# A new order of the work inside a Mamba batch: softplus parts joined on TensorE, projection in the y banks at the front, next batch's z at the end, a ninth read-out on GpSimd

## Chip, cores and metric

One core of a Trainium2 chip. The metric is the device time of one execution in microseconds (us), the median of three runs.

## What is computed

Eight sequences of 512 rows and 256 columns go through four layers, each followed by a residual and a layer norm: a Mamba block, a mixture of eight experts (top one), a second Mamba block, and a feed-forward layer whose weights are folded butterflies. The change touches the Mamba blocks alone:

```python
xz = x @ in_proj_w.T;  x_ssm, z = split(xz)
xc = silu(causal_conv(x_ssm, width 4) + conv_b)          # "u" in the kernel
dt_r, Bv, Cv = split(xc @ x_proj_w.T)
dt = softplus(dt_r @ dt_proj_w.T + dt_proj_b)            # "delta"
dA = exp(dt * A);  dBx = dt * Bv * xc                    # 16 states a channel
h[t] = dA[t] * h[t-1] + dBx[t];  y[t] = sum(h[t] * Cv[t]) + xc[t] * D
out = (y * silu(z)) @ out_proj_w.T                       # then x = norm(x + out)
```

## The kernel before

**Batch and steps.** A batch g is one sequence in one of the two Mamba layers; there are eight to a layer (b = 0 to 7), sixteen in all. Its 512 channels are four chunks c of 128, and a batch has 32 steps s: a chunk takes eight, of which the first four have the state pair j = 0 and the others j = 1. One step handles 32 channels by 4 state groups on the 128 partitions, and two states side by side: tiles of 128 x 1024.

**A step on each engine.** ScalarE (ACT) writes the decays exp(delta x A) into `ring`, a pair of double banks in PSUM (`decays`, L823 and L825). GpSimd (POOL) makes `dbu`, du times B, in SBUF, six buffers deep (`input_terms`, L579). VectorE (DVE) runs the scan over both (L1395), and multiplies the states by C into `prod`, eight slots deep (`read_out`, L1405). If `by_pool(t)` holds, which is so for every fourth step (s = 1, 5, 9, ...), the scan's result goes into the dbu buffer and GpSimd multiplies it (L591), in its own step s + 5. Then ring's half is free after the scan. Decays of step s wait until step s - 2 has given its half back. TensorE adds the products of four steps, and for a chunk's first group the skip term, into the y bank c % 2 (`state_sum`, L1153 and L1157); group n of a batch, steps 4n to 4n + 3, stands at its step 4n + 5. A product slot is free again when its group is summed.

**Work around the steps.** Each engine executes a fixed program, and tables (`PE_AT`, `ACT_AT`, `DVE_AT`, `POOL_AT`, L263 to L271) say behind which step each other piece stands. The pieces of the next batch, g + 1: transposes of x (`pre_T`), the x half of the input projection (`pre_X`), the convolution as 16 small matmuls a chunk (`conv`), a Silu over all of u (`pre_u`), `pre_xdbl`, and dt (`pre_dt`), with ScalarE's copies out of the two pj banks (`take_x`, `take_conv`, `take_dt`: two activations, Abs and Relu). Softplus is relu(v) + ln(1 + exp(-|v|)): `delta_exp`, `delta_ln` over all four chunks. `input_chunk` on GpSimd adds the two parts and multiplies by u; SyncE then stores the two tiles to HBM and loads them back spread over the partitions (`store_chunk`, `spread_chunk`), behind rows of B and C in one queue. The pieces of the batch itself: z (`gate_Z`, `take_z`), its Silu (`gate_z`, in the same step as `pre_u`). The pieces of the batch before: `gate` for the last chunk, the output projection (`project`), `residual`, `norm_stats`, on GpSimd `norm_power`, on ScalarE `normalise`. In the first Mamba layer the logits of the experts' gate for batch b - 2 (`gate_T`, `gate_columns`, `gate_logits`) use y bank 1; in the second, batches b = 0 to 3 also gather, add and normalise an expert's rows (`add_expert`, L1630). Exp, Silu and Ln need different activation tables, so a change from one to another shows as ACT_TABLE_LOAD.

Of the kernel before, what the change touches and what calls it, by code (L numbers as in the profile page):

```python
# [16 lines left out]
def build(nc, hbm, out):  # L17
# [25 lines left out]
    with ctx:  # L43
# [49 lines left out]
        POOL_READ = (1,)  # L93
# [103 lines left out]
        delta_ready, du_ready = sem("delta_ready"), sem("du_ready")  # L197
        dd_stored = [sem(f"dd_stored{c}") for c in range(C)]
# [53 lines left out]
        def is_last(b):  # L252
# [21 lines left out]
        for b in range(B):  # L274
            NORMS += [("expert", 0, b + EARLY)] if b + EARLY < B else []
            NORMS += [("mamba", 1, b - 1)] if b else []
# [5 lines left out]
        def by_pool(t):  # L282
            return t % Q in POOL_READ

# [225 lines left out]
        def _(pool):  # L510
# [83 lines left out]
            def mamba(lay):  # L594
                if lay == 0:
                    make_taps(0)
                for b in range(B):
                    g = b + lay * B
                    for s in range(STEPS):
                        for c in range(C):  # L600
                            if s == POOL_AT["delta"][c]:
                                if c == 0:
                                    if b < B - 1:
                                        input_chunk(g + 1, 0)
                                elif b:
                                    input_chunk(g, c)
# [4 lines left out]
                        if b and s == POOL_AT["norm"]:  # L611
# [105 lines left out]
        def _(act):  # L717
# [75 lines left out]

            def take_z(g, c):
# [54 lines left out]
            def mamba(lay):  # L849
# [23 lines left out]
                for b in range(B):  # L873
                    g = b + lay * B
                    for s in range(STEPS):
                        decays(g, s)
                        for c in range(C):
                            if s == ACT_AT["z"][c]:
                                take_z(g, c)
                        if s == ACT_AT["u"]:  # L880
                            gate_z(g)
                        if b < B - 1:
                            for k in range(K):
                                if s == ACT_AT["xT"][k]:
                                    pre_xT(g + 1, k)
                            for c in range(C):
                                if s == ACT_AT["x"][c]:
                                    take_x(g + 1, c)
                            for c in range(C):
                                if s == ACT_AT["conv"][c]:  # L890
                                    take_conv(g + 1, c)
                            if s == ACT_AT["u"]:
                                pre_u(g + 1)
                            if s == ACT_AT["xdbl"]:
                                pre_xdbl(g + 1, R)
                            for c in range(C):
                                if s == ACT_AT["dt"][c]:
                                    take_dt(g + 1, c)
                            if s == ACT_AT["exp"]:
                                delta_exp(g + 1)  # L900
                            if s == ACT_AT["ln"]:
                                delta_ln(g + 1)
                        if b and s == ACT_AT["norm"]:
                            normalise(b - 1, norm_no("mamba", lay, b - 1))
                        if not lay and b >= 2:
                            for k in range(K):
                                if s == ACT_AT["gate"][k]:
                                    gate_columns(b - 2, k, y[:, 1, :])
                            if s == ACT_AT["gate"][K]:
# [827 lines left out]
```

## Time and profile before

| what | value |
|---|---|
| median of 3 runs | 2575.17 us (2574.07 to 2576.87) |
| the profiled execution's own time | 2576.33 us |
| its span, first to last instruction | 2574.6 us |
| granted TensorE clock, mean | 0.836 |
| DVE, POOL, PE, ACT busy | 1900.3, 1876.5, 1826.8, 1316.5 us |
| first Mamba layer, experts, second Mamba layer, last layer | about 0 to 938, to 1412, to 2320, to 2575 us |

The span is a little shorter than the time, as launch and end lie outside. A busy share is an average over stages with different limits; within a Mamba layer the batches repeat, so one batch can be read in place of sixteen. The idle time before an instruction stands in square brackets, with what ended it. The clock is given as a share of 2.4 GHz: 1.0 or 0.5.

### The profile page before, as it was taken

Reading aid. Unit: us, or ns where it says so; the run is one execution under the profiler, and the core shown is the slowest. Engines: PE = TensorE matmul, PEld = TensorE weight load, DVE = VectorE, ACT = ScalarE, POOL = GpSimd, SP = SyncE. Lnnn points to the kernel's source line nnn. Section 1 sums busy time; section 2 is a strip of 40 time slices with the busy share of each in tenths; the row PEclk is TensorE's granted clock in tenths of the full one; section 3 lists DMA queues with packets and bytes.
Section 4 is the critical chain, followed back from the end, with each engine's and each line's share of the span. In section 5 each row is a group of like instructions: output and inputs, shape, how many; then the busy total and the mean of one; then the engine's idle time right before and its main releaser. Section 6 shows DMA issues by size and latency. Waiting matters only on the chain. (4 is left out here: it accounts for less than half of the span.)

```text
span 2574.6 us, 27712 instructions
## 1 busy us (share of the span) xinstructions
PE 1826.8 (71%) x8664; PEld 878.7 (34%) x8664; DVE 1900.3 (74%) x1495; ACT 1316.5 (51%) x2458; POOL 1876.5 (73%) x1018
## 2 busy tenths in 40 slices
PE   6756767678675443999996657575675767349997
PEld 2112222222222122888882111221222222015665
DVE  4999999999999962000035999999999999992222
ACT  5756667575666511222233565665757667442221
POOL 3999999999999927870004989999999999980000
PEclk9887978888787666999997868788787888769999
DMA  6564544535455335876534444536354543512000
GB/s 175 169 156 108 128 98 104 148 96 125 102 122 128 68 89 187 309 258 201 187 118 124 98 108 99 132 82 156 82 125 101 130 123 93 138 41 78 33 33 25
DMA packets 193376, 313.89 MB, mean 122 GB/s; under 512 B 32081, under 2 KB 83665, under 8 KB 190946
## 3 DMA queue, kind: packets, MB, share of 16 engines
q1 hardware_dynamic: 187010, 285.09, 42.8%
q0 software_dynamic: 6240, 27.27, 3.0%
q8 instruction: 61, 1.00, 0.2%
q14 instruction: 65, 0.53, 0.1%
HBM read 251.99 MB, written 56.10 MB: 120 GB/s over the span
## 5 line engine op out<-in xcount | busy, mean ns | idle before, releaser
L579 POOL TENSOR_TENSOR dbu<-du_rep,rows_bc 128x1024 f32<-128x1024 f32 x512 | 1194.2, 2361 | 97.9 <-DVE du_rep L1449 45.0
L1395 DVE TENSOR_TENSOR_SCAN ring<-ring,dbu 128x1024 f32<-128x1024 f32 x384 | 876.5, 2282 | 9.9 <-ACT ring L825 9.7
L825 ACT ACTIVATE ring<-delta_rep,a_neg 128x512 f32<-128x512 f32 (+1 forms) x1024 | 658.2, 674 | 0.8
L1405 DVE TENSOR_TENSOR prod<-ring,rows_bc 128x1024 f32<-128x1024 f32 x384 | 469.9, 1224 | 13.2
L1157 PE MATMUL y<-prod,stack 128*32 128x512 f32 x2048 | 347.4, 812 | 175.6 <-POOL prod L591 94.1
L823 ACT ACTIVATE ring<-zero_col 128x1 f32<-128x1 f32 x512 | 87.6, 171 | 597.6 <-DVE prod L1405 543.4
L591 POOL TENSOR_TENSOR prod<-dbu,rows_bc 128x1024 f32<-128x1024 f32 x128 | 302.1, 2361 | 25.1 <-DVE dbu L1395 25.1
L1395 DVE TENSOR_TENSOR_SCAN dbu<-ring,dbu 128x1024 f32<-128x1024 f32 x128 | 291.8, 2280 | 32.5 <-ACT ring L825 29.5
L1153 PE MATMUL y<-u,skip 32*32 32x512 f32 x512 | 103.5, 891 | 266.3 <-DVE prod L1405 246.7
L1603 DVE TENSOR_TENSOR yt<-pj,b 128x512 f32<-128x512 f32 x23 | 15.9, 691 | 330.0 <-PE pj L1288 330.0
L1157 PEld LDWEIGHTS y<-prod,stack 128*32 128x32 f32 x2048 | 67.0, 134 | 436.2 <-issue 312.0
L534 POOL TENSOR_SCALAR ve<-mv 128x4 f32<-128x4 f32 x32 | 7.3, 229 | 270.7 <-DVE mv L1458 269.5
L1088 PE MATMUL pj<-xs,taps 32*32 32x509 f32 (+3 forms) x1792 | 200.7, 590 | 5.4 <-ACT xs L757 5.4
L657 POOL DMA_INDIRECT yg<-y_sorted,dest x32 | 31.9, 998 | 217.4 <-DMA y_sorted<-yt 208.9
L1288 PE MATMUL pj<-w,hid 128*128 128x256 f32 x736 | 162.7, 379 | 0.0
L1114 PE MATMUL pj<-xT,w_in 128*128 128x512 f32 x256 | 130.7, 657 | 30.2 <-ACT yz L797 30.2
L1288 PEld LDWEIGHTS pj<-w,hid 128*128 128x128 f32 x736 | 138.1, 190 | 17.9
L1104 PE MATMUL pj<-xd_row,w_dt 16*128 16x512 f32 (+1 forms) x112 | 86.0, 907 | 79.5 <-ACT delta L783 52.1
L1077 PE MATMUL pj<-xT,w_in 128*128 128x512 f32 x224 | 115.9, 665 | 28.6 <-ACT xT L721 28.6
L1668 DVE TENSOR_TENSOR x<-x,pj 128x512 f32 x16 | 11.0, 687 | 162.6 <-PE pj L1367 162.6
L936 ACT ACTIVATE hid<-ring,b 128x256 f32<-128x256 f32 x92 | 38.6, 471 | 168.4 <-PE ring L1275 168.4
L1153 PEld LDWEIGHTS y<-u,skip 32*32 32x32 f32 x512 | 11.8, 123 | 323.5 <-DVE prod L1405 276.7
(194 smaller groups left out, 2625.6 us busy)
## 6 DMA issues: line engine op xcount, KB each, us to landing
delta_rep<-chunk_scratch SPq DMA_DIRECT2D x248, 256.0 KB, 4.6
du_rep<-chunk_scratch SPq DMA_DIRECT2D x248, 256.0 KB, 7.5
w<-in_W SPq DMA_DIRECT2D x46, 1024.0 KB, 5.7
rows_bc<-xdbl_scratch SPq DMA_DIRECT2D x256, 128.0 KB, 2.9
chunk_scratch<-delta SPq DMA_DIRECT2D x62, 256.0 KB, 2.1
chunk_scratch<-du SPq DMA_DIRECT2D x62, 256.0 KB, 2.3
bf_w<-in_up_w POOLq DMA_DIRECT2D x7, 1024.0 KB, 7.0
bf_w<-in_down_w POOLq DMA_DIRECT2D x7, 1024.0 KB, 8.2
```

The lines of the kernel that those rows point to most:

```text
L579: nc.gpsimd.tensor_tensor(out=dbu[:, t % DBU, :, :], in0=du_rep[:, c % 2, i:i + 1, :].broadcast_to([P, 2, L]), in1=rows_bc[:, 0, 2 * j:2 * ...
L591: nc.gpsimd.tensor_tensor(out=prod[:, t % PRODS, :, :], in0=dbu[:, t % DBU, :, :], in1=rows_bc[:, 1, 2 * j:2 * j + 2, :], op=ALU.mult).the ...
L823: nc.scalar.activation(ring[:, s % 2, 1, 0:1], zero_col[:, :], ACT.Copy)
L825: a = nc.scalar.activation(ring[:, s % 2, i, i:L], delta_rep[:, c % 2, q, i:L], ACT.Exp, scale=a_neg[:, c, q, 2 * j + i:2 * j + i + 1])
L1077: i = nc.tensor.matmul(pj[:, c % 2, :], w_in[:, k, c * P:(c + 1) * P], xT[:, k, :], start=(k == 0), stop=(k == K - 1))
L1088: i = nc.tensor.matmul(pj[rows, c % 2, k:L], taps[rows, c, PAD - k, :], xs[rows, c % 2, 0:L - k], start=(k == 0), stop=(k == PAD), tile_po ...
L1114: i = nc.tensor.matmul(pj[:, c % 2, :], w_in[:, k, DI + c * P:DI + (c + 1) * P], xT[:, k, :], start=(k == 0), stop=(k == K - 1))
L1153: nc.tensor.matmul(y[rows, c % 2, :], skip[rows, c, :], half(u, g)[rows, c, :], start=True, stop=False, tile_position=(DL * q, DL * q))
L1157: m = nc.tensor.matmul(y[DL * q:DL * (q + 1), c % 2, :], stack[:, :], prod[:, (Q * n + q) % PRODS, i, :], start=False, stop=(j == PAIRS - ...
L1288: m = nc.tensor.matmul(banks[6 + s][:, r * D:(r + 1) * D], hid[:, f, r * P:(r + 1) * P], w2[:, s, f, :], start=(f == 0), stop=(f == FB - 1))
L1395: nc.vector.tensor_tensor_scan(out=term if by_pool(t) else decay, data0=decay, data1=term, initial=0.0, op0=ALU.mult, op1=ALU.add).then_in ...
L1405: nc.vector.tensor_tensor(out=prod[:, s % PRODS, :, :], in0=ring[:, s % 2, :, :], in1=rows_bc[:, 1, 2 * j:2 * j + 2, :], op=ALU.mult).then ...
```

## The change

- `delta` is no longer relu part plus ln part by a GpSimd add. TensorE multiplies both by the identity into a pj bank (`join_delta`), ScalarE copies the sum back (`take_delta`), and GpSimd only multiplies by u. All batches but the first of each layer are made so.
- The output projection of the batch before goes from steps 21 and 23 to step 4, and into the y banks (`out_bank`) in place of pj; state_sum(g, 0), put at step 7, waits for the first residual, the third group for the second. The residuals stand at VectorE's steps 6 and 7.
- z of the next batch is projected at steps 26 to 29, and not at the front of its own batch.
- `POOL_READ_TOO = (15,)`: GpSimd makes the read-out of step 15 as well, nine of 32.
- The tables have one form for a layer's first batch and one for the others: both Silus at step 14 (16 before), dt taken at 18 and 19 (20, 21), Exp and Ln at 20 and 21 (22, 23), normalise at 19 in the first Mamba layer and 13 in the second (31), statistics at 14 and 8 (26), gates at 16, 20, 27 and 3 (18, 20, 27, 3), the expert's rows at 14 (15).
- In the first Mamba layer the gate logits of batch 6 move from behind the loop into the last batch.

```diff
-        POOL_READ = (1,)
+        POOL_READ, POOL_READ_TOO = (1,), (15,)
-        PE_AT = dict(Z=(0, 0, 2, 2), T=(4, 4), X=(6, 6, 11, 11), conv=(8, 9, 13, 14), xdbl=17, dt=(18, 18, 19, 19),
-                     out=(21, 21, 23, 23))
-        ACT_AT = dict(z=(2, 2, 4, 4), xT=(6, 6), x=(8, 8, 13, 13), conv=(10, 11, 15, 16), u=16, xdbl=18,
-                      dt=(20, 20, 21, 21), exp=22, ln=23, norm=31)
-        DVE_AT = dict(gate=(18, 20, 27, 3), res=(23, 25), stats=26, expert=15)
-        POOL_AT = dict(delta=(28, 1, 8, 15), norm=31, gather=5, expert=21)
-        ACT_AT["expert"] = 24
+        PE_FIRST = dict(Z=(0, 0, 2, 2), T=(4, 4), X=(6, 6, 11, 11), conv=(8, 9, 13, 14), xdbl=17, dt=(18, 18, 19, 19),
+                        delta=(24, 24, 26, 26), Z_next=(28, 28, 30, 30))
+        PE_LATER = dict(T=(0, 0), X=(2, 2, 9, 10), out=(4, 4, 4, 4), sum=7, conv=(6, 7, 11, 12), gate=(8, 9, 11), xdbl=15,
+                        dt=(17, 17, 18, 18), delta=(22, 22, 24, 24), Z_next=(26, 26, 28, 28), gate_last=(20, 20, 22))
+        ACT_FIRST = dict(z=(2, 2, 4, 4), xT=(6, 6), x=(8, 8, 13, 13), conv=(10, 11, 15, 16), u=16, xdbl=18,
+                         dt=(20, 20, 21, 21), exp=22, ln=23, delta=(25, 25, 27, 27), z_next=(29, 29, 31, 31), expert=22)
+        ACT_LATER = dict(xT=(1, 1), x=(4, 4, 11, 11), conv=(8, 9, 13, 14), gate=(9, 10, 13), u=14, xdbl=16,
+                         dt=(18, 18, 19, 19), exp=20, ln=21, delta=(23, 23, 25, 25), z_next=(27, 27, 29, 29),
+                         norm=(19, 13), expert=22, gate_last=(21, 21, 23))
+        DVE_AT = dict(gate=(16, 20, 27, 3), first_gate=18, res=(6, 7), stats=(14, 8), expert=14)
+        POOL_AT = dict(delta=(28, 31, 1, 5), first_delta=30, norm=(21, 15), gather=5, expert=21)
...
-        PE_AT["gate"], ACT_AT["gate"] = (5, 7, 10), (6, 8, 12)
...
         def by_pool(t):
-            return t % Q in POOL_READ
+            return t % Q in POOL_READ or t % STEPS in POOL_READ_TOO
...
+        def out_bank(g, j):
+
+            return (pj if g % B == B - 1 else y)[:, j, :]
...
             def input_chunk(g, c):
 
-                pool.wait_ge(ln_ready, g + 1)
+                pool.wait_ge(delta_made, later_chunks(g, c))
                 pool.wait_ge(u_ready, g + 1)
-                nc.gpsimd.tensor_tensor(out=delta[:, c, :], in0=delta[:, c, :], in1=du[:, c, :],
-                                        op=ALU.add).then_inc(delta_ready, 1)
-                pool.wait_ge(delta_ready, C * g + c + 1)
                 nc.gpsimd.tensor_tensor(out=du[:, c, :], in0=delta[:, c, :], in1=half(u, g)[:, c, :],
                                         op=ALU.mult).then_inc(du_ready, 1)
...
+            def take_delta(g, c):
+
+                act.wait_ge(delta_ps, later_chunks(g, c))
+                nc.scalar.activation(delta[:, c, :], pj[:, c % 2, :], ACT.Copy).then_inc(delta_made, 1)
...
+            def join_delta(g, c):
+
+                pe.wait_ge(ln_ready, g + 1)
+                if c >= 2:
+                    pe.wait_ge(delta_made, later_chunks(g, c - 2))
+                for k, t in enumerate((delta, du)):
+                    m = nc.tensor.matmul(pj[:, c % 2, :], ident[:, :], t[:, c, :], start=(k == 0), stop=(k == 1))
+                m.then_inc(delta_ps, 1)
...
             def gate_Z(g, c):
-                if c < 2:
+                if c >= 2:
+                    pe.wait_ge(z_sb, C * g + c - 1)
+                elif g % B:
+                    pe.wait_ge(delta_made, later_chunks(g, C - 1))
+                else:
                     pe.wait_ge(dt_sb, C * (g + 1))
-                    ge(pe, res_done, 2 * (g - 1))
-                else:
-                    pe.wait_ge(z_sb, C * g + c - 1)
...
             def project(g, i):
 
                 pe.wait_ge(y_free, C * (g + 1))
-                b = g % B
-                if b == B - 1:
-                    ge(pe, res_done, 2 * g)
-                elif b == B - 2:
-                    pe.wait_ge(z_sb, C * (g + 2))
-                else:
-                    pe.wait_ge(dt_sb, C * (g + 3))
                 for c in range(C):
-                    m = nc.tensor.matmul(pj[:, i // 2, (i % 2) * D:(i % 2 + 1) * D],
+                    m = nc.tensor.matmul(out_bank(g, i // 2)[:, (i % 2) * D:(i % 2 + 1) * D],
...
+                    if c < 2 and g % B:
+                        pe.wait_ge(res_done, 2 * (g - 1) + c + 1)
...
-                        t = STEPS * g + s - SUM_LAG - Q + 1
-                        if t >= STEPS * lay * B and t % Q == 0:
-                            state_sum(t // STEPS, t % STEPS // Q)
+                        at = PE_LATER if b else PE_FIRST
+                        r = s - SUM_LAG - Q + 1
+                        if r % Q == 0 and (r > 0 or b and r < 0 or not b and r == 0):
+                            state_sum(g if r >= 0 else g - 1, r % STEPS // Q)
+                        if b and s == at["sum"]:
+                            state_sum(g, 0)
```

## Rows read from the trace of the kernel before

**Rows 1.** Windows view: length, PE, PEld, DVE, ACT, POOL busy, clock, DMA, GB/s.

```profile
485.60:595.10 109.50, 78.23 (x400) 27.65 (x400) 105.23 (x72) 72.59 (x134) 105.30 (x53) 0.83 0.48 116
```

**Rows 2.** Timeline of DVE: start, duration, line, tiles, idle before; steps 17, 18, 24, 26.

```profile
433.58 2.29 DVE L1395 TENSOR_TENSOR_SCAN dbu<-ring,dbu 128x1024 f32<-128x1024 f32 x1 [3.00 <-ACT ring L825]
435.79 2.27 DVE L1395 TENSOR_TENSOR_SCAN ring<-ring,dbu 128x1024 f32<-128x1024 f32 x1
...
439.24 0.68 DVE L1412 TENSOR_TENSOR yz<-y,yz 128x512 f32<-128x512 f32 x1
439.83 2.29 DVE L1395 TENSOR_TENSOR_SCAN ring<-ring,dbu 128x1024 f32<-128x1024 f32 x1
...
457.55 2.30 DVE L1395 TENSOR_TENSOR_SCAN ring<-ring,dbu 128x1024 f32<-128x1024 f32 x1 [0.41 <-ACT ring L825]
...
467.27 1.40 DVE L1454 BATCH_NORM_STATS2 stats<-x 128x6 f32<-128x256 f32 x4
...
469.00 2.27 DVE L1395 TENSOR_TENSOR_SCAN ring<-ring,dbu 128x1024 f32<-128x1024 f32 x1
...
543.03 2.29 DVE L1395 TENSOR_TENSOR_SCAN dbu<-ring,dbu 128x1024 f32<-128x1024 f32 x1 [3.00 <-POOL dbu L579]
```

**Rows 3.** Timeline of ACT, steps 16 to 24 of the same batch, and its normalise.

```profile
425.16 1.28 ACT L801 ACT_TABLE_LOAD   x1
...
430.95 1.28 ACT L825 ACT_TABLE_LOAD   x1
432.25 1.30 ACT L825 ACTIVATE ring<-delta_rep,a_neg 128x512 f32<-128x512 f32 x2
...
440.75 0.67 ACT L782 ACTIVATE du<-pj,chan 128x512 f32<-128x512 f32 x1
...
441.89 0.68 ACT L782 ACTIVATE du<-pj,chan 128x512 f32<-128x512 f32 x1
...
447.14 0.17 ACT L823 ACTIVATE ring<-zero_col 128x1 f32<-128x1 f32 x1
...
456.22 1.30 ACT L825 ACTIVATE ring<-delta_rep,a_neg 128x512 f32<-128x512 f32 x2
...
480.21 2.06 ACT L833 ACTIVATE x<-x,shift,rstd 128x256 f32<-128x256 f32 x4
```

**Rows 4.** Groups by line of the whole run: busy us, mean ns, idle before.

```profile
L1405 DVE TENSOR_TENSOR prod<-ring,rows_bc 128x1024 f32<-128x1024 f32 x384 | 469.9, 1224 | 13.2
L591 POOL TENSOR_TENSOR prod<-dbu,rows_bc 128x1024 f32<-128x1024 f32 x128 | 302.1, 2361 | 25.1 <-DVE dbu L1395 25.1
...
L546 POOL TENSOR_TENSOR delta<-delta,du 128x512 f32<-128x512 f32 x56 | 71.5, 1276 | 4.1 <-ACT du L792 4.1
```

**Rows 5.** Timeline of POOL, its step 8 of the same batch.

```profile
393.70 6.97 POOL L579 TENSOR_TENSOR dbu<-du_rep,rows_bc 128x1024 f32<-128x1024 f32 x3 [1.98 <-DMA du_rep<-chunk_scratch]
```

**Rows 6.** Timeline of DVE, a batch with an expert, after step 15.

```profile
1582.58 8.78 DVE L1630 SCALAR_TENSOR_TENSOR x<-yg,w_top,x 128x256 f32<-128x256 f32 x4
```

**Rows 7.** Timeline of PE in the first of these batches.

```profile
401.17 3.63 PE L1088 MATMUL pj<-xs,taps 32*32 32x512 f32 x32
...
415.56 1.06 PE L1153 MATMUL y<-u,skip 32*32 32x512 f32 x8
416.55 1.92 PE L1157 MATMUL y<-prod,stack 128*32 128x512 f32 x16
...
442.13 3.75 PE L1104 MATMUL pj<-xd_row,w_dt 16*128 16x512 f32 x4 [4.72 <-ACT delta L783]
...
447.67 3.64 PE L1157 MATMUL y<-prod,stack 128*32 128x512 f32 x16
451.24 7.17 PE L1129 MATMUL pj<-w_out,yz 128*128 128x256 f32 x32
```

**Rows 8.** Windows view around the projection; columns as in rows 1.

```profile
451.30:458.40 7.10, 7.10 (x38) 5.99 (x40) 6.62 (x6) 7.05 (x10) 6.85 (x5) 1.00 0.20 74
437.70:451.20 13.50, 9.07 (x28) 1.90 (x28) 13.40 (x10) 11.46 (x21) 13.36 (x7) 0.50 0.01 2
```

More of the change, by code:

```diff
@@ L610, in mamba @@
                             read_out(t)
-                        if b and s == POOL_AT["norm"]:
+                        if b and s == POOL_AT["norm"][lay]:
                             norm_power(norm_no("mamba", lay, b - 1), True)
@@ L876, in mamba @@
                         decays(g, s)
+                        at = ACT_LATER if b else ACT_FIRST
                         for c in range(C):
-                            if s == ACT_AT["z"][c]:
+                            if not b and s == at["z"][c]:
                                 take_z(g, c)
-                        if s == ACT_AT["u"]:
+                        if s == at["u"]:
                             gate_z(g)
@@ L906, in mamba @@
                             for k in range(K):
-                                if s == ACT_AT["gate"][k]:
+                                if s == at["gate"][k]:
                                     gate_columns(b - 2, k, y[:, 1, :])
-                            if s == ACT_AT["gate"][K]:
+                            if s == at["gate"][K]:
                                 gate_out(b - 2, y[:, 1, :])
-                        if lay and s == ACT_AT["expert"] and b + EARLY < B:
+                        if not lay and b == B - 1:
+                            for k in range(K):
+                                if s == at["gate_last"][k]:
+                                    gate_columns(b - 1, k, pj[:, k, :])
+                            if s == at["gate_last"][K]:
+                                gate_out(b - 1, pj[:, 0, :])
+                        if lay and s == at["expert"] and b + EARLY < B:
                             normalise(b + EARLY, norm_no("expert", 0, b + EARLY))
                 if not lay:
-                    for b in (B - 2, B - 1):
-                        for k in range(K):
-                            gate_columns(b, k, y[:, 0, :] if b < B - 1 else pj[:, k, :])
-                        gate_out(b, y[:, b % 2, :])
+                    for k in range(K):
+                        gate_columns(B - 1, k, pj[:, k, :])
+                    gate_out(B - 1, y[:, 1, :])
             def experts():
@@ L1205, in mamba @@
                             for k in range(K):
-                                if s == PE_AT["T"][k]:
+                                if s == at["T"][k]:
                                     pre_T(g + 1, k)
                             for c in range(C):
-                                if s == PE_AT["X"][c]:
+                                if s == at["X"][c]:
                                     pre_X(g + 1, c)
                             for c in range(C):
-                                if s == PE_AT["conv"][c]:
+                                if s == at["conv"][c]:
                                     conv(g + 1, c)
-                            if s == PE_AT["xdbl"]:
+                            if s == at["xdbl"]:
                                 pre_xdbl(g + 1, R)
                             for c in range(C):
-                                if s == PE_AT["dt"][c]:
+                                if s == at["dt"][c]:
                                     pre_dt(g + 1, R, c)
+                            for c in range(C):
+                                if s == at["delta"][c]:
+                                    join_delta(g + 1, c)
+                            for c in range(C):
+                                if s == at["Z_next"][c]:
+                                    gate_Z(g + 1, c)
                         if b:
                             for i in range(TT):
-                                if s == PE_AT["out"][i]:
+                                if s == at["out"][i]:
                                     project(g - 1, i)
@@ L1224, in mamba @@
                             for k in range(K):
-                                if s == PE_AT["gate"][k]:
-                                    pe.wait_ge(y_free, C * g)
+                                if s == at["gate"][k]:
+                                    pe.wait_ge(res_done, 2 * g)
                                     gate_T(b - 2, k, y[:, 1, :])
-                            if s == PE_AT["gate"][K]:
+                            if s == at["gate"][K]:
                                 gate_logits(b - 2, y[:, 1, :])
-                if not lay:
-                    pe.wait_ge(y_free, C * g + C - 1)
-                    gate_T(B - 2, 0, y[:, 0, :])
+                        if not lay and b == B - 1:
+                            for k in range(K):
+                                if s == at["gate_last"][k]:
+                                    gate_T(b - 1, k, pj[:, k, :])
+                            if s == at["gate_last"][K]:
+                                gate_logits(b - 1, pj[:, 0, :])
                 state_sum(g, GROUPS - 1)
                 if not lay:
-                    gate_T(B - 2, 1, y[:, 0, :])
+                    pe.wait_ge(lg_sb, B - 1)
                 for i in range(TT):
```

53 lines of the change are left out of this document (30 added, 23 removed).

## The prediction

> **What bounds the kernel now.** I read the page for the busy shares, then one batch on each engine in the timelines, because the two Mamba layers repeat a batch of 32 steps sixteen times. VectorE (DVE) works 105.2 us of a 109.5 us stretch, one batch long, and GpSimd (POOL) 105.3; ScalarE (ACT) 72.6 and TensorE 78.2 [rows 1]. A share does not say which wait ends last, so I went step by step through VectorE [rows 2]. A step takes 3.46 us, scan and read-out (435.79 to 439.24), or 2.2 us if GpSimd does the read-out (433.58 to 435.79). A gate adds 0.60 us (to 439.83). VectorE waits only twice in the batch: 3.00 us before step 17 and 0.41 us before step 24. The wait before step 17 comes back one batch later (543.03 less 433.58 is 109.45 us, the batch's length). Without the two waits a batch is 109.45 - 3.41 = 106.04 us.
>
> Both waits are ScalarE's. It makes the decays of step s only when step s-2 is done with its half of ring, so it can be about one step ahead. Before step 17 it ran two 2048-column Silus, a take_conv and two table loads between two decays: from the end of decays(16), just before 425.16, to that of decays(17), 432.25 + 1.30, 8.4 us [rows 3]. Decays themselves take 1.5 us from their release, so that is 1.5 + 8.4 = 9.9 us, in which VectorE had steps 15 and 16, 6.9 us: 9.9 - 6.9 = 3.0, the wait shown. This sum, which gives back what was measured, is the tool for the rest. So VectorE with ScalarE's two jams sets the time; GpSimd is 2 us behind it (below).
>
> **Ninth read-out to GpSimd.** VectorE's step 15 shrinks from 3.46 to 2.2: -1.26 us in each of 16 batches, -20.2 us. GpSimd loses four adds of 1.28 us and gets one read-out of 2.36 us a batch [rows 4]: 2.7 us less. Its work without idle is 32 terms and 8 read-outs at 2.31 to 2.54 us start to start, eight chunk operations and the norm, 107.9 us; after, 105.1 us. It is not the bound unless all of ScalarE's jams go. The Trainium skill (GPSIMD Engine Reference, 4.1 Engine selection) says that elementwise work belongs on VectorE, GpSimd being about 2 times slower; the trace agrees, 2.36 against 1.22 us. By that rule alone the move would cost GpSimd 1.1 us more than VectorE gains; the four adds that leave pay for it.
>
> **The Silu jam, moved from step 16 to 14.** The same 8.4 us now stand between decays(14) and decays(15), 9.95 us from the end of step 12. VectorE has step 13, which is a GpSimd step and short, and step 14: 2.2 + 3.46 = 5.65 us. In layer 0 the norm statistics are put behind step 14 and fill 1.73 us (467.27 to 469.00 [rows 2]). The wait is 9.95 - 7.4 = 2.6 us for 3.0. In layer 1 the statistics stand at step 8, and ScalarE's normalise (2.06 us [rows 3]) at step 13 delays decays(14) by 0.7: 5.0 us for 3.0. The ninth read-out's step comes behind the jam, so it does not deepen it. In the four layer-1 batches that add an expert, the 8.8 us of adds [rows 6] stand at this place, before and after, and hide it. In layer 0's first batch the jam stays at 16, behind a step 15 that is now short: 4.3 for 3.0. In the two last batches there is one Silu: about -0.5 and +1.4. Sum: 6 x -0.4, 3 x 2.0, +1.3, +0.9 = +5.8 us.
>
> The Trainium skill (ScalarE: Activation LUTs, What ACT_TABLE_LOAD costs) gives about 2.66 us a switch with its drain. The trace has 1.28 us and the next activation right behind [rows 3]. By the page the layer-0 wait would be 2 x 1.38 longer, 5.4 us; I go by the row.
>
> **The Exp and Ln jam, moved from 20-23 to 18-21.** From decays(22) to the end of decays(24) ScalarE took 10.3 us [rows 3]: two decays, Exp, Ln, two loads. Now, counted from the end of step 16: decays(18) ends at 1.5, two take_dt (1.15 us each) at 3.8, decays(19) at 5.2, the other two at 7.55, then the same 10.3 ends decays(22) at 17.9. VectorE wants it after a gate, 17, 18, 19, 20, a gate and 21: 0.6 + 2.2 + 3 x 3.46 + 0.6 + 2.2 = 15.95. Wait 1.95 for 0.41, +1.5. In layer 0 the normalise is put at step 19, inside this chain (before, at 31, where ScalarE was idle): +2.06 more, 4.0 for 0.4. Sum: 6 x 3.6 + 6 x 1.5 = +30.6 us.
>
> **dt queued behind the ninth read-out.** TensorE's projection of dt for steps 18 and 19 stands behind state_sum(3), which needs all products of steps 12 to 15. Product 15 is now made by GpSimd, in its own step 20: after scan 15 (2.3) and 2.36 us, 4.85 us after VectorE starts step 15. ScalarE wants dt(0) at 7.15. Behind its take_dt are queued decays(19) and all of the jam above, so lateness adds to it in full. A state_sum of 16 instructions takes 1.92 us at clock 1.0 and 3.64 at 0.5; two dt chunks took 3.75 at half clock, so I count 1.9 a chunk there and 0.95 at full clock [rows 7, 8]: ready at 7.9 or at 10.4, the second chunk 0.7 later than wanted. Late by 0.7 to 3.9 us. TensorE would have been idle some 5 us before; around the 4.7 us of idle that end at 442.13 the granted clock was 0.5, that is 1.2 GHz and not 2.4, for 13.5 us [rows 7, 8], which speaks for the upper end; that the state_sum comes first and is itself heavy work speaks for less. I take the middle, 2.3 us in 12 batches: +27.6 us.
>
> **Projection at the front.** It may start only after gate 3 of the batch before, 13.3 us into the batch. At full clock it takes 7.17 us [rows 7, 8], to 20.6; conv(0) 3.6, state_sum(0) with its skip 1.06 + 1.92 less their overlap, 2.9, conv(1) 3.6: 30.6 us [rows 7]. ScalarE stands at take_conv(1) in step 9, ahead of decays(10); in layer 0 the gate columns follow there and in step 10, each behind a transpose of 0.7 us. Decays(10) are ready at 33.4 where VectorE wants them at 32.55, and step 11 loses as much again: 1.7 us, 0.2 in the batch without gate. The residuals (steps 6, 7) wait for nothing. If the start of the projection runs at half clock, likely after the idle 4 to 5 us before it, 1 to 3.5 us are added; I take 1.4: 5 x 3.1 + 1.5 = +17 us in layer 0. In layer 1 no gate columns, and the statistics at step 8 give 1.73 us of cover: nothing, but about 1.5 a batch if that cover is gone.
>
> **Costed at nothing.** The joins are four products of 512 columns one after the other for a chunk, no more than the 1.92 us of a state_sum, whose 16 run four at a time [rows 7]. They run while VectorE has steps 22 to 25, and their four copies (no longer than a take_dt's half, 0.6 us) in ScalarE steps that have 2 us free; at half clock throughout they would cost 1.6 us a batch. The z of the next batch leaves the front and goes to steps 26 to 29, where TensorE had nothing but two state sums. The multiply for chunk 1 comes earlier, but its DMA stands behind rows that wait for VectorE's step 31, so GpSimd gets it as early in the batch as before (in the trace its wait for it, 2.0 us, ends at 393.70 [rows 5]).
>
> **Sum.** -20.2 + 5.8 + 30.6 + 27.6 + 17 = +60.8 us on the profiled execution's 2576.3; its time is 1.2 above the median, so 2636. Layer-0 batches would be near 116 us for 109.45.
>
> **Rivals.**
> (1) Forecast, chance 0.5: 2636.
> (2) TensorE keeps its clock. Then dt is late by 0.7 and the front costs 1.7: -20.2 + 5.8 + 30.6 + 8.4 + 8.7 = +33, so 2608. For it: more matmuls (join) keep TensorE busy. Against: the idle stretches stand just where it counts. 0.22.
> (3) The y banks become the neck. If the projection runs wholly at half clock (14.3 us), state_sum(0) ends at about 36 us, VectorE's read-out of step 8 (29.2), which needs its product slot, waits some 6 us in 12 batches, 3.5 of them beyond what the front already costs: 2636 + 12 x 3.5 = 2678. 0.12.
> (4) Faster: ScalarE does keep pace, and a batch falls to GpSimd's 105.1. From decays(14) to decays(22) it has 32.7 us of work plus 2.5 of ring waits, VectorE 29.0; this must fall below 29, for instance by starting decays earlier than I take them. Nine plain batches x -4.35, seven others x -1.3: -48, so 2527. For it: all of the -1.26 is sure, and both fillings (statistics, gates) were at hand. Against: the same sum reproduces both waits of before. 0.12.
> (5) The terms just cancel: 0.04.
>
> **Numbers.** Faster by over 0.2% (about what a measurement of this kernel tells from no change) 0.12, within it 0.04, slower 0.84. The range 2590 to 2665 leaves out (4), (5) and most of (3).
>
> **What would show it.** VectorE's waits: before step 15 about 2.6 us in layer 0 and 5 in layer 1; before steps 19, 20 and 22 together 5 to 8; before 10 and 11 in layer 0 2 to 4. TensorE's state_sum(3) released by GpSimd's product, at clock 0.5. A layer-0 batch of 112 to 118 us. Wrong would be a batch under 109 us, ScalarE idle between steps 18 and 22, or take_dt not waiting for TensorE.

## The result and the profile after

The changed kernel takes **2642.48 us** (median of 4, 2641.81 to 2645.82) against 2576.02 us (2574.07 to 2578.22, 4 runs) of the kernel before, run on the same chip: ratio **1.0259**, 95% interval 1.0245 to 1.0273. It is 66 us slower; forecast was 2636. The profiled execution took 2645.8 us with a span of 2643.6, 69.0 more than the 2574.6 of before.

The page of the changed kernel first: busy times, then groups of part 5 (busy us, mean ns, idle before and its releaser).

```profile
PE 1921.6 (73%) x8888; PEld 937.7 (35%) x8888; DVE 1881.7 (71%) x1479; ACT 1343.9 (51%) x2514; POOL 1842.9 (70%) x978
...
L1436 DVE TENSOR_TENSOR_SCAN ring<-ring,dbu 128x1024 f32<-128x1024 f32 x368 | 840.8, 2285 | 91.5 <-ACT ring L838 90.6
...
L1436 DVE TENSOR_TENSOR_SCAN dbu<-ring,dbu 128x1024 f32<-128x1024 f32 x144 | 328.1, 2279 | 36.0 <-ACT ring L838 36.0
```

VectorE works 18.6 us less than before (1900.3), GpSimd 33.6 less (1876.5); both have become idle. Nearly all of VectorE's idle time ahead of a scan, 126.6 of 127.5 us, ends with ScalarE's decays. One batch of layer 0 shows it (columns as in [rows 1]):

```profile
392.00:509.30 117.30, 85.30 (x416) 31.75 (x416) 104.43 (x71) 74.58 (x138) 100.80 (x50) 0.85 0.47 108
```

It lasts 117.3 us for 109.5, with VectorE at 104.4 us and no engine busier. It is the fourth of layer 0; the other rows of this section are from it too. VectorE's waits in it, which answer to the 3.00 and 0.41 us of [rows 2], stand before steps 10, 11, 15, 19, 20 and 22:

```profile
426.67 2.30 DVE L1436 TENSOR_TENSOR_SCAN ring<-ring,dbu 128x1024 f32<-128x1024 f32 x1 [1.97 <-ACT ring L838]
430.85 2.30 DVE L1436 TENSOR_TENSOR_SCAN ring<-ring,dbu 128x1024 f32<-128x1024 f32 x1 [0.63 <-ACT ring L838]
447.79 2.29 DVE L1436 TENSOR_TENSOR_SCAN dbu<-ring,dbu 128x1024 f32<-128x1024 f32 x1 [2.55 <-ACT ring L838]
462.03 2.30 DVE L1436 TENSOR_TENSOR_SCAN ring<-ring,dbu 128x1024 f32<-128x1024 f32 x1 [2.25 <-ACT ring L838]
467.60 2.30 DVE L1436 TENSOR_TENSOR_SCAN ring<-ring,dbu 128x1024 f32<-128x1024 f32 x1 [2.01 <-ACT ring L838]
476.59 2.30 DVE L1436 TENSOR_TENSOR_SCAN ring<-ring,dbu 128x1024 f32<-128x1024 f32 x1 [2.64 <-ACT ring L838]
```

Behind ScalarE stands TensorE, and behind TensorE GpSimd. TensorE's timeline in the same batch, front and middle; it answers to [rows 7]:

```profile
405.33 8.96 PE L1157 MATMUL y<-w_out,yz 128*128 128x256 f32 x32 [6.06 <-DVE yz L1453]
414.22 3.62 PE L1113 MATMUL pj<-xs,taps 32*32 32x512 f32 x32
...
445.15 3.63 PE L1120 MATMUL pj<-u,w_x 128*48 128x512 f32 x8 [1.90 <-ACT u L777]
...
452.65 3.00 PE L1187 MATMUL y<-prod,stack 128*32 128x512 f32 x16 [3.86 <-POOL prod L600]
455.57 7.33 PE L1129 MATMUL pj<-xd_row,w_dt 16*128 16x512 f32 x8
```

TensorE waits 3.86 us for GpSimd's product 15, then does state_sum(3), and only then dt, for which ScalarE has been waiting 2.73 us. After both idle stretches the granted clock is low; in the windows below the clock stands third from the end. The first two cover the start and the rest of the projection and what follows it, the third state_sum(3), the fourth dt:

```profile
405.40:408.90 3.50, 3.50 (x8) 2.75 (x9) 3.46 (x3) 0.83 (x3) 0.00 (x0) 0.50 1.04 218
409.10:414.20 5.10, 5.10 (x25) 4.22 (x23) 5.07 (x3) 2.52 (x5) 4.77 (x3) 1.00 0.27 96
452.70:455.50 2.80, 2.80 (x16) 0.53 (x16) 2.80 (x3) 1.39 (x3) 2.63 (x3) 0.62 1.06 213
455.60:462.90 7.30, 7.30 (x11) 2.13 (x8) 5.01 (x4) 4.71 (x9) 6.99 (x6) 0.50 0.42 85
```

ScalarE's timeline, from dt to the decays of step 22, answers to [rows 3]:

```profile
457.74 0.69 ACT L790 ACTIVATE du<-pj,chan 128x512 f32<-128x512 f32 x1 [2.73 <-PE pj L1129]
...
464.20 2.08 ACT L846 ACTIVATE x<-x,shift,rstd 128x256 f32<-128x256 f32 x4
466.16 0.18 ACT L836 ACTIVATE ring<-zero_col 128x1 f32<-128x1 f32 x1
466.25 1.31 ACT L838 ACTIVATE ring<-delta_rep,a_neg 128x512 f32<-128x512 f32 x2
467.48 1.92 ACT L796 ACTIVATE du<-du 128x2048 f32<-128x2048 f32 x1
...
470.69 1.28 ACT L800 ACT_TABLE_LOAD   x1
471.99 1.91 ACT L800 ACTIVATE du<-du 128x2048 f32<-128x2048 f32 x1
...
475.26 1.30 ACT L838 ACTIVATE ring<-delta_rep,a_neg 128x512 f32<-128x512 f32 x2
```

From 457.74 to 476.6 ScalarE has no pause, and VectorE waits three times in it.

**Where the 69 us are.** VectorE's idle stretches in all batches but the last of layer 0, added up by step from both traces (the forecast of -20.2 is for all sixteen batches):

| Term | Before | After | Difference | Forecast |
|---|---|---|---|---|
| VectorE not idle | 1626.3 | 1608.6 | -17.7 | -20.2 |
| Silu jam: steps 15, 17 | 30.4 | 35.8 | +5.3 | +5.8 |
| Exp/Ln jam with normalise: 20, 22, 23, 24 | 7.1 | 48.6 | +41.5 | +30.6 |
| Late dt or x_dbl: step 19 | 0 | 20.2 | +20.2 | +27.6 |
| Front: steps 8 to 11 | 0 | 17.2 | +17.2 | +17 |
| Others: 7, 14; before 9, 12 | 4.3 | 6.1 | +1.8 | 0 |

They sum to the 68.3 us by which these batches are longer. The rest of the 69.0 is small: from the first scan of layer 0's last batch to the first scan of layer 1 it takes 0.8 us less, ahead of the first batch 1.1 less, and behind the last scan 2.7 more. From first scan to first scan, layer 0's second to seventh batch take 114.4 to 119.0 us, for 109.45 before; the three plain batches of layer 1 take 112.5.

### The profile page after: what moved, and what is told of

Its sections match the earlier page's. It is cut to its first block and busy times, and to the rows that moved or that the text cites. A ratio compares the mean times of both kernels' runs of the same rounds, so it can differ in the third digit from the quotient of the medians.

```text
span 2643.6 us, 28102 instructions
## 1 busy us (share of the span) xinstructions
PE 1921.6 (73%) x8888; PEld 937.7 (35%) x8888; DVE 1881.7 (71%) x1479; ACT 1343.9 (51%) x2514; POOL 1842.9 (70%) x978
## 3 DMA queue, kind: packets, MB, share of 16 engines
q8 instruction: 62, 1.02, 0.2%
## 5 line engine op out<-in xcount | busy, mean ns | idle before, releaser
L1436 DVE TENSOR_TENSOR_SCAN ring<-ring,dbu 128x1024 f32<-128x1024 f32 x368 | 840.8, 2285 | 91.5 <-ACT ring L838 90.6
L1187 PE MATMUL y<-prod,stack 128*32 128x512 f32 x2048 | 325.1, 764 | 255.3 <-DVE prod L1446 151.6
L1446 DVE TENSOR_TENSOR prod<-ring,rows_bc 128x1024 f32<-128x1024 f32 x368 | 450.6, 1225 | 13.4 <-PE y L1187 0.5
L600 POOL TENSOR_TENSOR prod<-dbu,rows_bc 128x1024 f32<-128x1024 f32 x144 | 338.7, 2352 | 74.7 <-DVE dbu L1436 74.5
L1436 DVE TENSOR_TENSOR_SCAN dbu<-ring,dbu 128x1024 f32<-128x1024 f32 x144 | 328.1, 2279 | 36.0 <-ACT ring L838 36.0
L1157 PE MATMUL y<-w_out,yz 128*128 128x256 f32 x448 | 129.6, 460 | 78.7 <-DVE yz L1453 78.7
L1183 PE MATMUL y<-u,skip 32*32 32x512 f32 x512 | 86.4, 751 | 100.3 <-DVE prod L1446 86.5
L1329 PEld LDWEIGHTS pj<-w,hid 128*128 128x128 f32 x736 | 138.3, 190 | 17.7
L1157 PEld LDWEIGHTS y<-w_out,yz 128*128 128x128 f32 x448 | 104.9, 238 | 111.1 <-DVE yz L1453 92.1
L1140 PE MATMUL pj<-xT,w_in 128*128 128x512 f32 x256 | 119.8, 612 | 28.0 <-ACT yz L810 21.5
L1408 PE MATMUL pj<-f_down,f_hid 128*128 128x256 f32 x512 | 111.8, 379 | 0.0
```

Of the source, the lines that this page charges most:

```text
L600: nc.gpsimd.tensor_tensor(out=prod[:, t % PRODS, :, :], in0=dbu[:, t % DBU, :, :], in1=rows_bc[:, 1, 2 * j:2 * j + 2, :], op=ALU.mult).the ...
L1140: i = nc.tensor.matmul(pj[:, c % 2, :], w_in[:, k, DI + c * P:DI + (c + 1) * P], xT[:, k, :], start=(k == 0), stop=(k == K - 1))
L1157: m = nc.tensor.matmul(out_bank(g, i // 2)[:, (i % 2) * D:(i % 2 + 1) * D], half(yz, g)[:, c, i * P:(i + 1) * P], w_out[:, c, :], start=(c ...
L1187: m = nc.tensor.matmul(y[DL * q:DL * (q + 1), c % 2, :], stack[:, :], prod[:, (Q * n + q) % PRODS, i, :], start=False, stop=(j == PAIRS - ...
L1329: m = nc.tensor.matmul(banks[6 + s][:, r * D:(r + 1) * D], hid[:, f, r * P:(r + 1) * P], w2[:, s, f, :], start=(f == 0), stop=(f == FB - 1))
L1408: m = nc.tensor.matmul(banks[6 + i // 2][:, (i % 2) * D:(i % 2 + 1) * D], f_hid[:, f, i * P:(i + 1) * P], f_down[:, f, :], start=(f == 0), ...
```

## Experiments

All ratios are to the kernel before on the same chip; the change itself stands at 1.0259. 0.001 is 2.6 us, and each interval reaches 4 us or so to either side, so parts are compared by their waits where the ratios lie close. Waits are VectorE's. The edits of the tables are shown by the entries that change.

**Normalise later.** In layer 0 it goes from step 19, inside ScalarE's Exp/Ln chain, to step 26; the last gate moves with it.

```diff
-PE_LATER gate_last=(20, 20, 22)     ACT_LATER norm=(19, 13), gate_last=(21, 21, 23)
+PE_LATER gate_last=(27, 27, 29)     ACT_LATER norm=(26, 13), gate_last=(28, 28, 30)
```

> Changed kernel with one edit: in layer 0 ScalarE's normalise goes from step 19 to step 26 (and the gate logits of batch 6 a few steps later, as they need it). Theory (ScalarE's chain from step 18 to 22 is what VectorE waits for): the 2.0 to 2.5 us wait before step 20 goes in the six layer-0 batches, the one before step 22 stays, 6 x 2.06 = 12 us less, 2630 us. Rival (TensorE's late dt sets these waits, the normalise only fills a gap): 0 to 3 us less, about 2641.

2637.19 us, ratio 1.0221 (1.0204 to 1.0238), 10 us better than the change. The wait before step 20 (2.0 to 2.5 us in six batches) is gone, and that before step 22 is unchanged. (The waits at the front and before step 19 grew by about 4 us together.) The rows are steps 19 and 22, with no wait between them:

```profile
459.27 2.30 DVE L1436 TENSOR_TENSOR_SCAN ring<-ring,dbu 128x1024 f32<-128x1024 f32 x1 [1.78 <-ACT ring L838]
471.89 2.30 DVE L1436 TENSOR_TENSOR_SCAN ring<-ring,dbu 128x1024 f32<-128x1024 f32 x1 [2.64 <-ACT ring L838]
```

So an instruction in this chain of ScalarE's costs what it lasts: 2.06 us of normalise, 2.0 us of wait.

**Ninth read-out at step 27.**

```diff
-        POOL_READ, POOL_READ_TOO = (1,), (15,)
+        POOL_READ, POOL_READ_TOO = (1,), (27,)
```

> Changed kernel with GpSimd's ninth read-out at step 27 in place of step 15, nothing else. Theory (state_sum(3), and behind it dt, waits for GpSimd's product of step 15): VectorE's waits before step 19 go (11.5 us in layer 0, 2.0 and 4.5 in layer 1), and the first batch's wait at step 17 falls from 4.3 to 3.0: about 20 us less, 2622. Rival (TensorE is late because its clock is at half after its own idle time, whoever makes product 15): under 4 us less, about 2640.

2640.52 us, 1.0246 (1.0229 to 1.0263): a miss against the 2622 expected, and not told apart from the change. The waits before step 19 are gone but for 0.4 us, and step 17 of the first batch is back at 3.0. But they come up elsewhere: 8.5 and 8.3 us before step 0 of each layer's second batch, and those before step 14 grew from 5.4 to 9.7 us.

```profile
164.12 2.30 DVE L1436 TENSOR_TENSOR_SCAN ring<-ring,dbu 128x1024 f32<-128x1024 f32 x1 [8.50 <-ACT ring L838]
```

In a layer's first batch TensorE's z for chunks 2 and 3 of the next batch (step 30) stands behind state_sum(6) (step 29), which now waits for a product that GpSimd makes in the next batch's first steps, and there GpSimd itself stood 6.7 us, by a cause that the row does not name:

```profile
149.49 2.35 POOL L588 TENSOR_TENSOR dbu<-du_rep,rows_bc 128x1024 f32<-128x1024 f32 x1 [6.68 <-issue]
151.79 2.34 POOL L600 TENSOR_TENSOR prod<-dbu,rows_bc 128x1024 f32<-128x1024 f32 x1
```

The changed kernel has GpSimd standing 6.33 us at the same place, and VectorE loses nothing by it. A GpSimd product is late by as much as GpSimd runs behind, and whatever TensorE has queued behind its sum pays.

**Two convolutions ahead of the projection.** They fill the stretch in which TensorE waits for the last gate.

```diff
-PE_LATER conv=(6, 7, 11, 12)     ACT_LATER x=(4, 4, 11, 11)
+PE_LATER conv=(3, 3, 11, 12)     ACT_LATER x=(3, 3, 11, 11)
```

> Changed kernel with the first two convolution chunks at TensorE's step 3, ahead of the projection (and ScalarE's copies for them at 3), in place of steps 6 and 7 behind it. Theory (ScalarE stands at take_conv(1) and the gate columns behind the projection): VectorE's waits before steps 10 and 11 go, 15 us in layer 0 and 1.5 in layer 1, about 2626 us; TensorE runs on from its products into the projection, which then shows clock 1.0. Rival (the place of the projection itself makes them, by state_sum(0) and the transposes behind it): under 4 us less, 2640.

2629.56 us, 1.0199 (1.0182 to 1.0216): 15 us better. The waits before steps 10 and 11 are gone, and the projection runs at clock 1.0, in 7.17 us for 8.96:

```profile
396.12 7.05 PE L1113 MATMUL pj<-xs,taps 32*32 32x512 f32 x64 [0.77 <-ACT xs L765]
403.10 7.17 PE L1157 MATMUL y<-w_out,yz 128*128 128x256 f32 x32
```

Part of it comes back as lateness of dt: the second batch now waits 4.1 us before step 19, for 0.3.

**The ninth read-out alone, in the kernel before.**

```diff
-        POOL_READ = (1,)
+        POOL_READ, POOL_READ_TOO = (1,), (15,)
-            return t % Q in POOL_READ
+            return t % Q in POOL_READ or t % STEPS in POOL_READ_TOO
```

> The kernel before with one part of the change alone: GpSimd also makes the read-out of step 15. Theory: VectorE saves 1.26 us a batch, but the wait before step 17 grows from 3.0 to 4.3, and xdbl, which stands behind state_sum(3), is late by about 4 us (wait before step 19), as in the changed kernel's first batch: about 4 us more in each of 13 batches, 2620 to 2630 us. Rival 1 (the engine is unloaded and nothing is queued behind it): 16 x 1.26 less, 2556. Rival 2 (GpSimd, at 107.9 + 2.5 us a batch, becomes the bound): about 2586.

2639.02 us, 1.0237 (1.022 to 1.0254). This part, alone, costs nearly what the whole change costs, and more than the 2620 to 2630 us expected. In before's table x_dbl is behind state_sum(3) as well as dt; TensorE, then ScalarE, then VectorE in one plain batch:

```profile
452.15 3.64 PE L1157 MATMUL y<-prod,stack 128*32 128x512 f32 x16 [11.02 <-POOL prod L591]
455.72 4.50 PE L1095 MATMUL pj<-u,w_x 128*48 128x512 f32 x8
```

```profile
460.25 0.59 ACT L775 ACTIVATE xd_row<-pj 48x512 f32<-48x512 f32 x1 [9.21 <-PE pj L1095]
```

```profile
449.76 2.29 DVE L1395 TENSOR_TENSOR_SCAN dbu<-ring,dbu 128x1024 f32<-128x1024 f32 x1 [4.27 <-ACT ring L825]
...
462.16 2.30 DVE L1395 TENSOR_TENSOR_SCAN ring<-ring,dbu 128x1024 f32<-128x1024 f32 x1 [6.06 <-ACT ring L825]
```

TensorE was idle 11 us for one product and did the sum at a granted clock of 0.50. Waits before step 19 sum to 62 us. The 4.27 is the 4.3 that the working gave for a Silu jam behind a short step 15.

**Filler products ahead of state_sum(3)**, to hold TensorE's clock, in all but the first batches.

```diff
                             if s == at["xdbl"]:
                                 pre_xdbl(g + 1, R)
+                                if b:
+                                    for _ in range(4):
+                                        nc.tensor.matmul(pj[:, 1, :], ident[:, :], half(u, g + 1)[:, 0, :],
+                                                         start=True, stop=True)
```

> Changed kernel plus four filler products (128x128x512, identity by u, into a pj bank that is overwritten next) on TensorE between pre_xdbl and state_sum(3), in 12 batches; their result is used by nothing. Theory (half of dt's lateness is the half clock after TensorE's idle time): state_sum(3) takes 1.9 us and a dt chunk 0.95, VectorE's waits before step 19 fall from 9.8 us to about 2 in layer 0 and from 4.5 to 1.5 in layer 1: about 10 us less, ratio to the kernel before 1.022. Rival (only the wait for GpSimd's product counts, or the filler itself delays state_sum(3)): unchanged or some us more, ratio 1.026 to 1.028.

2643.01 us, 1.0257 (1.024 to 1.0274): no gain, a miss. At its place the filler did its work: the sum takes 1.92 us for 3.00, and in layer 0 the wait before step 19 is gone in all filled batches but one.

```profile
452.24 1.92 PE L1187 MATMUL y<-prod,stack 128*32 128x512 f32 x16 [0.24 <-POOL prod L600]
```

But the waits before the read-out of step 8 and before step 14 grew by 4.5 us, those before step 10 by 1.6, and plain batches of layer 1, which had none before step 19, now have 0.9 to 2.1. The half clock is thus a part of dt's lateness; removing it there alone does not pay. Why the other waits grew is not shown.

**Three repairs together, ninth read-out at step 11.** The first and third edit above, and

```diff
-        POOL_READ, POOL_READ_TOO = (1,), (15,)
+        POOL_READ, POOL_READ_TOO = (1,), (11,)
```

> Changed kernel with three edits together: normalise of layer 0 at 26, convolution of the first two chunks ahead of the projection, and the ninth read-out at step 11, where state_sum(2) has nothing urgent behind it. Theory: the waits before steps 10, 11, 19 and 20 go, those before 15 (2.6 us, layer 1 4.7) and 22 (2.6) stay, and there is no new wait at the batch's start as with step 27. Layer-0 batches near 110.4 us for 117, layer-1 plain batches as they were, near 112.3: about 2596 us, ratio 1.007. Rival (the waits move to the next neck, as with step 27): ratio above 1.013.

2612.89 us, 1.0138 (1.0121 to 1.0154), where the theory had 1.007 and the rival (the waits move on) above 1.013. Layer 0's second to seventh batch come to 109.2 to 110.2 us, near the 109.45 of before. But each layer's first batch follows the other table (`PE_FIRST`), where the convolutions of chunks 2 and 3 stand behind state_sum(2) and so behind product 11: it takes 113.5 and 121.4 us (106.5 and 117.3 before), with these waits in layer 0; and the waits before step 14 in layer 1 grew from 5.4 to 14.3 us, by a cause not shown:

```profile
107.36 2.30 DVE L1436 TENSOR_TENSOR_SCAN ring<-ring,dbu 128x1024 f32<-128x1024 f32 x1 [6.30 <-ACT ring L838]
115.76 2.29 DVE L1436 TENSOR_TENSOR_SCAN dbu<-ring,dbu 128x1024 f32<-128x1024 f32 x1 [4.85 <-ACT ring L838]
```

**A candidate to beat both.** The whole middle goes back to before's places (gate Silu 16, x_dbl 17, dt 18 and 19, Exp 22, Ln 23), joins and z two steps later, GpSimd's chunk 0 at step 30, statistics and adds at 16, ninth read-out at 11. ScalarE's table for the later batches takes the places of `ACT_FIRST` for x_dbl, dt, the joins' copies and z, and the expert's pieces go to 26 on ScalarE and 24 on GpSimd; these entries are not in the lines shown.

```diff
-PE_LATER  conv=(6, 7, 11, 12), xdbl=15, dt=(17, 17, 18, 18), delta=(22, 22, 24, 24), Z_next=(26, 26, 28, 28), gate_last=(20, 20, 22)
+PE_LATER  conv=(3, 3, 11, 12), xdbl=17, dt=(18, 18, 19, 19), delta=(24, 24, 26, 26), Z_next=(28, 28, 30, 30), gate_last=(27, 27, 29)
-ACT_LATER u=14, exp=20, ln=21, norm=(19, 13)     DVE_AT stats=(14, 8)      POOL_AT delta=(28, 31, 1, 5), norm=(21, 15)
+ACT_LATER u=16, exp=22, ln=23, norm=(26, 17)     DVE_AT stats=(16, 16)     POOL_AT delta=(30, 31, 1, 5), norm=(21, 20)
```

> The same parts of the change (joins, y-bank projection, z at the end, nine read-outs), in another order: both Silus at 16 as before, with the statistics and the first gate on VectorE behind step 16; dt, Exp and Ln at 20 to 23 as before; convolution ahead of the projection; ninth read-out at 11; normalise at 26 in layer 0 and 17 in layer 1. Theory (the order is what cost, the parts save): waits 0.7 us before step 17 and 1.6 before step 24, plain batches near 107.5 us for 109.45, 2550 to 2560 us, ratio 0.992. Rival (the parts themselves, more TensorE and ScalarE work, hold it back): ratio 1.0 or above.

2624.61 us, 1.0181 (1.0164 to 1.0198): a clear miss. GpSimd runs about five steps ahead of VectorE, and the DMA that spreads chunk 0 starts only after its step 30. So it stands still in the next step 0; the row names no releaser, but in the trace the chunk's last load lands at 491.76, 0.12 us before the row starts:

```profile
482.92 2.37 POOL L588 TENSOR_TENSOR dbu<-du_rep,rows_bc 128x1024 f32<-128x1024 f32 x1
491.88 2.36 POOL L588 TENSOR_TENSOR dbu<-du_rep,rows_bc 128x1024 f32<-128x1024 f32 x1 [6.59 <-issue]
```

Its product 29 is then late, the last state sum too, and VectorE loses 12.8 us before step 4, besides 24.8 before step 18 in layer 1, where the normalise had gone, and more in other places: its waits sum to 125.6 us, for 42.2 in the kernel before. So the early Exp and Ln of the change seem to have a use, feeding chunk 0 in time; no run here moves them alone.

**Ninth read-out at step 27 in the kernel before.** Same edit as in the fourth experiment, with (27,).

> The kernel before with the ninth read-out alone, at step 27. Nothing urgent stands behind state_sum(6) there (z is at the front). Theory (GpSimd is the next bound: 107.9 + 2.5 us a batch): plain batches near 110.4 us for 109.45, VectorE's waits released by dbu: about 2584 us, ratio 1.003. Rival 1 (VectorE's 1.26 us a batch comes out): 2558, ratio 0.993. Rival 2 (a queue behind the late product, as at 15): ratio above 1.01.

2585.19 us, 1.0029 (1.0019 to 1.0039). That is the number expected from GpSimd's load, but the way to it is another. VectorE has 1.26 us less to do in a batch, and layer 0's third to seventh batch stay at 109.3 to 109.6 us: the waits before steps 17 and 19 grew by as much, and ScalarE's decays end them, not GpSimd's dbu. GpSimd begins product 13 of layer 0's fourth to sixth batch 8.2 to 9.0 us after the scan's end, for 6.0 to 6.3 before; state_sum(3) and x_dbl wait for it on TensorE, and ScalarE waits for x_dbl:

```profile
432.64 3.64 PE L1157 MATMUL y<-prod,stack 128*32 128x512 f32 x16 [4.30 <-POOL prod L591]
```

In a stretch of one batch's length GpSimd is at 106.6 us, VectorE at 104.0:

```profile
330.00:439.50 109.50, 76.99 (x401) 27.48 (x400) 104.02 (x70) 72.31 (x134) 106.56 (x53) 0.81 0.49 116
```

**The ninth read-out undone in the changed kernel.**

```diff
-        POOL_READ, POOL_READ_TOO = (1,), (15,)
+        POOL_READ, POOL_READ_TOO = (1,), ()
```

> The changed kernel with the ninth read-out back on VectorE; all else as changed. Theory (the batch's end is set by queues that wait for one another: each late product of GpSimd holds the next state sum, and TensorE's and ScalarE's work for the next batch stands behind it): VectorE gets 1.26 us of work back in each of 16 batches (+20), and loses the waits before step 19 (0.3 to 3.8 us in 12 batches, 20 together) and 1.3 at step 17; the waits at 10, 11, 15, 20 and 22 stay, as they belong to other parts. Sum 2638 to 2641, ratio 1.024 to 1.026: the ninth read-out, which costs before 63 us when it is put in alone, is worth nothing either way here. Rival (each part costs what it costs alone): without it 63 us come back and 2580 to 2590, ratio 1.002 to 1.006. Rival (VectorE's own work sets the end after all): 2662, ratio 1.034.

2638.31 us, 1.0237 (1.022 to 1.0254), as expected: 4 to 6 us better, hardly clear of the noise, for the 61 us that the same edit costs alone. Waits before step 19 fall from 20.2 to 1.1 us, before step 20 from 12.5 to 8.4; VectorE's idle time falls by 26.5 us in all, and it works 18.1 us more. State_sum(3) takes 1.92 us again, and dt comes right behind it:

```profile
445.24 1.92 PE L1187 MATMUL y<-prod,stack 128*32 128x512 f32 x16 [2.62 <-DVE prod L1446]
447.09 1.98 PE L1129 MATMUL pj<-xd_row,w_dt 16*128 16x512 f32 x4
```

**Three parts undone at once**: this edit, the late normalise, the early convolutions.

> The changed kernel with three parts undone: ninth read-out back on VectorE, the normalisation of the expert's batch in layer 0 at step 26 (the last gate two steps before and after it moved with it), and the first two convolution chunks at step 3 so that the projection stands behind them. Theory: 10 us and 15 us come back as from those two parts one by one, and as little as nothing from the ninth read-out: 2612 to 2617, ratio 1.014 to 1.016; plain batches of layer 0 near 111, with waits of 2.5 before step 15 (Silu's jam) and 2.3 to 2.6 before step 22 (Exp and Ln behind the table loads). Rival (parts cost what they cost alone: ninth read-out 63, the others 25): 2555, ratio 0.992, faster than before.

2611.22 us, 1.0133 (1.0116 to 1.015), slightly better than expected; with the three repairs (1.0138), from which it cannot be told apart, it is the best form of the change found. Layer 0's second to seventh batch take 110.4 to 110.9 us, with only the two jams left:

```profile
432.85 2.30 DVE L1436 TENSOR_TENSOR_SCAN ring<-ring,dbu 128x1024 f32<-128x1024 f32 x1 [2.55 <-ACT ring L838]
...
458.10 2.30 DVE L1436 TENSOR_TENSOR_SCAN ring<-ring,dbu 128x1024 f32<-128x1024 f32 x1 [2.27 <-ACT ring L838]
```

It is 31.5 us of span above before, 30.4 of them VectorE's idle time: 22.3 in the Exp/Ln jam (29.4 for 7.1 us), 6.6 before step 14, about 4.5 in the Silu jam, less the waits of before that are gone. No kernel tried beats the one before.

## Why the prediction was right, and where its steps were not

**Right in direction, size and shape.** 2642.5 lies 6.5 us above the forecast of 2636; terms that were too small (the Exp/Ln jam of layer 1's first batch, step 14) and one that was too large (late dt) partly cancel in it. The mechanism named for it, ScalarE's queue late before steps 15, 19, 20 and 22 and the front late before 10 and 11, is what the trace has. The experiments take it apart: when the normalise (10 us), the front (15) or the ninth read-out is moved, the waits assigned to it go, though with the ninth read-out at step 27 others come up. Rival 4, ScalarE keeping pace, falls with every wait of the profile; rival 3, y banks as the neck, with a projection of 8.96 us, of which only the start was at clock 0.5. Rival 5 falls with the ratio.

**Silu jam.** Waits of 2.55, 4.67 and 4.28 us, forecast 2.6, 5.0 and 4.3; +5.3 us for +5.8.

**Exp/Ln jam and late dt, taken together: +61.7 for +58.2.** The table counts by step, and what stands before step 22 is not all the jam's. In layer 0 the waits before steps 20 and 22 together are 4.6 us, less 0.4 of before, where 3.6 was the term; in layer 1 they are 2.6 for 1.95: 0.65 too little in each of twelve batches, 7.7 us. Layer 1's first batch, counted at nothing, adds 2.2. That normalise is 2.0 us of layer 0's wait is shown. The 0.65 us too many are dt's lateness, which comes out here too. In a plain batch of layer 1 nothing waits before step 19, but ScalarE has waited 0.71 us for dt, and VectorE then waits 2.58 us before step 22:

```profile
2004.04 0.69 ACT L790 ACTIVATE du<-pj,chan 128x512 f32<-128x512 f32 x1 [0.71 <-PE pj L1129]
```

With three parts undone, where dt comes in time, the wait before step 22 is 1.8 us (1.95 was forecast), and 2.3 where the fourth chunk's dt is 0.4 us late. Step 22 of the third batch of layer 0 there:

```profile
347.19 2.30 DVE L1436 TENSOR_TENSOR_SCAN ring<-ring,dbu 128x1024 f32<-128x1024 f32 x1 [1.79 <-ACT ring L838]
```

In the changed kernel VectorE's waits before 19, 20 and 22, less 1.8 and in layer 0 less the 2.06 of normalise, come within 0.25 us of ScalarE's waits for dt in each of the twelve batches.

**Late dt: right as a mechanism, its sum partly by luck.** TensorE waits for GpSimd's product 15, state_sum(3) at clock 0.62 takes 3.00 us, dt runs at 0.5. The lateness is 0.3 to 2.9 us before step 19 in six layer-0 batches, 1.4 to 1.7 in three expert batches, and none in the plain ones of layer 1: 14.3 us, and with the 7.7 before step 22 22.0, for the 27.6 forecast. The term of 2.3 us a batch was thus too large, above all for the plain batches of layer 1, where only the 0.65 stands. The 5.9 us of the first batches (below), counted at nothing, made up for it. The clock held in those plain batches, as rival 2 had it:

```profile
2000.96 1.92 PE L1187 MATMUL y<-prod,stack 128*32 128x512 f32 x16 [2.54 <-POOL prod L600]
```

Rival 2 (dt late by 0.7) was thus true of these batches and false of the kernel.

**Missed: the first batches.** They keep before's table, where x_dbl too stands behind state_sum(3), and the shortened step 15 hits it. TensorE, then ScalarE, in the first batch:

```profile
106.53 3.64 PE L1187 MATMUL y<-prod,stack 128*32 128x512 f32 x16 [9.01 <-POOL prod L600]
110.10 4.57 PE L1120 MATMUL pj<-u,w_x 128*48 128x512 f32 x8
```

```profile
114.71 0.59 ACT L783 ACTIVATE xd_row<-pj 48x512 f32<-48x512 f32 x1 [6.96 <-PE pj L1120]
```

VectorE loses 3.8 and 2.0 us; nothing was forecast. The change had moved x_dbl ahead of the sum for the later batches only. Over all batches the same makes 62 us of waits, as the kernel before with the ninth read-out shows.

**Missed: step 14 in layer 1.** The second batch waits 4.83 us, because ScalarE's normalise at step 13 wants what GpSimd makes at its step 15, and waits 5.01 us for it:

```profile
1625.76 2.08 ACT L846 ACTIVATE x<-x,shift,rstd 128x256 f32<-128x256 f32 x4 [5.01 <-POOL shift L551]
```

**Front: right, +17.2 for +17** (15.3 in layer 0; 1.9 in layer 1, where nothing was put), though the start at half clock cost 1.8 us (8.96 less 7.17) for the 1.4 taken. **Ninth read-out itself:** VectorE's batches hold 17.7 us less (fifteen of them, where the term gives 18.9); GpSimd's busy time fell by 33.6, which is 56 x 1.276 less 16 x 2.36. **Costed at nothing:** joins, z and chunk 1 caused no wait of their own that stands in the trace, save perhaps 0.85 us before step 23 in layer 1's first batch; none was tried alone.

## What to carry to other kernels

When an operation moves to a slower engine, look not at its cost there but at what is queued, on every engine, behind the one that reads its result; and do so for each table of places, the first round's too. A step that gets shorter loses its cover for the engine beside it. The cost of a part depends on the order around it: one edit cost 61 us alone and 4 to 6 in company, so parts are to be undone from the whole as well as added to the base.

## What the runs showed of the hardware

One idle stretch of 3.86 us ahead of state_sum(3) went with a granted clock of 0.62 and then 0.5 (2.4 and 1.2 GHz are 1.0 and 0.5) for the 7.3 us of dt behind it; with 0.24 us of idle in place of it the same sum took 1.92 us for 3.00. The restored clock was worth nothing by itself: four fillers that restored it there left the time at 1.0257. The join of a chunk is two pairs of products of 512 columns with the identity. In the last experiment a pair lasts 1.02 us and the two of the second chunk together 1.9 us (from 457.38 to 459.26), in place of GpSimd's add of 1.28 us; no wait of VectorE could be put down to it.
